# Three of four rotary tiles move to GpSimd, and half of the heads enter the output projection early

### Which function is being tuned?

```python
q, k = _rope(x @ Wq.T), _rope(x @ Wk.T); v = x @ Wv.T
kmean = k.reshape(B, NC, C, H, D).mean(axis=2)           # chunks of 32 keys
gate = einsum('bshd,bnhd->bhsn', q, kmean)               # own chunk kept, 3 more chosen
p = softmax(where(allowed, q k^T * scale, NEG)); o = p v
o = o * rsqrt(mean(o*o) + eps) * w * sigmoid(x @ Wg1.T @ Wg2.T)
x = layernorm(x + o @ Wo.T)
h_e = relu(x @ w1_e + b1_e)     # 2 shared and 16 routed experts, width 176
y = sum over shared (h w2 + b2) + sum over the top 4 (gating_e * (h_e w2_e + b2_e))
x = layernorm(x + (x + y))      # the MoE returns its input plus y
```

### Which lines change?

VectorE keeps the rotation of tile 0. ScalarE copies tiles 1 to 3 from PSUM to SBUF and GpSimd rotates them there. The head transposes and the output projection are split in halves of 128 head columns; the first half's transposes stand before the projection of tile 2. In the router and the experts' first product, the products with the high part of x1 come first, for both halves of the width. The rank rows of the output gate are made in two row groups of 256 tokens, and the chunk gates only for chunks that can be chosen. The first experts' chunk uses PSUM bank 2. VectorE's block of key means goes ahead of the router's gates.

```diff
+PRODUCTS = [(0, 0, 0), (0, 0, 1), (1, 0, 0), (1, 0, 1), (0, 1, 0), (1, 1, 0)]
...
     # tensor: turn
             def turn(b, m, more):
+                pe.wait_ge(dve_rope, b + 1)
+                pe.wait_ge(pool_rope, (NT - 1) * b + 1)
+                transpose_q(b, 0, 2)
                 rank_rows(b)
-                pe.wait_ge(dve_rope, b * NT + 2)
-                transpose_q(b, 0, 2)
                 chunk_means(b, 0, 2)
                 if m is not None:
                     x1_transpose(m)
-                    router(m)
-                    up(m, 0, 0)
-                pe.wait_ge(dve_rope, (b + 1) * NT)
+                pe.wait_ge(pool_rope, (NT - 1) * (b + 1))
                 chunk_means(b, 2, NT)
                 transpose_q(b, 2, NT)
                 if m is not None:
+                    up(m, 0, 0)
                     up(m, 0, 1)
+                    router(m)
                     up(m, 0, 2)
                 chunk_gates(b)
...
     # tensor: end of a turn
+                def heads_out(k):
+                    pe.wait_ge(act_p, (b + 1) * TU + RING)
+                    pe.wait_ge(dve_on, b * (NG // 2) + (k + 1) * NG // 4)
+                    for j in range(NT):
+                        mm = pe.transpose(PS[:, BK_A[k], j * P:(j + 1) * P], eg[:, j, k * P:(k + 1) * P], ident)
+                    mm.then_inc(pe_aT, 1)
...
                 if more:
-                    project(b + 1, 1, NT - 1)
-                pe.wait_ge(dve_on, (b + 1) * (NG // 2))
...
+                    project(b + 1, 1, 2)
+                heads_out(0)
+                if more:
+                    project(b + 1, 2, NT - 1)
+                heads_out(1)
+                project_out(0)
+                project_out(1)
                 if more:
                     project(b + 1, NT - 1, NT)
...
     # scalar
+            def raw_qk(b, j):
+                n = (NT - 1) * b + j - 1
+                act.wait_ge(pe_proj, b * NT + j + 1)
+                act.wait_ge(pool_hp, max(b - 1, 0) * NC + 2)
+                if n >= 2:
+                    act.wait_ge(pool_rope, n - 1)
+                nc.scalar.activation(qkr[:, n % 2, :], PS[:, j, :], ACT.Copy).then_inc(act_qk, 1)
...
                 for k in range(KT):
+                    if more:
+                        raw_qk(b + 1, k + 1)
                     act.wait_ge(pe_aT, b * KT + k + 1)
...
                 if more:
+                    copy_v(b + 1, 0, 1)
                     stack_high(b + 1, 0, 2)
-                    copy_v(b + 1)
+                    raw_qk(b + 1, 3)
+                    copy_v(b + 1, 1, 2)
...
     # gpsimd
+            def rope(b, j):
+                n = (NT - 1) * b + j - 1
+                pool.wait_ge(act_qk, n + 1)
...
+                nc.gpsimd.tensor_tensor(w, t, sj, ALU.mult)
+                nc.gpsimd.tensor_tensor(o, t, cj, ALU.mult)
+                pool.drain()
+                nc.gpsimd.tensor_tensor(o[:, :, 0, :], o[:, :, 0, :], w[:, :, 1, :], ALU.subtract)
+                nc.gpsimd.tensor_tensor(o[:, :, 1, :], o[:, :, 1, :], w[:, :, 0, :], ALU.add)
+                pool.drain()
+                pool.sem_inc(pool_rope, 1)
+            def turn(b, m, more):
+                if b == 0:
+                    rope(0, 1)
+                    rope(0, 2)
                 settled_wait(pool, pe_pv, b * NG + 2)
                 nc.gpsimd.memset(EQ[:, :, :, CR:HW].bitcast(F32), 0.0)
                 nc.gpsimd.memset(EK[:, :, :, CR + NCH:HW].bitcast(F32), 0.0)
+                rope(b, 3)
...
                 causal(NG - 1, 1)
+                if more:
+                    rope(b + 1, 1)
+                    rope(b + 1, 2)
...
     # vector: turn
-                rope(b, 2, 3)
                 if m is not None:
                     x1T_parts(m)
-                rope(b, 3, NT)
-                if m is not None:
-                    route(m, b)
+                    block_diagonal(b)
+                    route(m)
...
                 if more:
-                    rope(b + 1, 0, 2)
+                    rope(b + 1)
```

More of the change, by code:

```diff
@@ L118, in build @@
         CENT = sb("CENT", [P, 2, KT, NE], F16)
-        WG2 = sb("WG2", [P, D])[ROW_G1:ROW_G1 + HD, :]
+        WG2 = sb("WG2", [P, D])
         CF = sb("CF", [P, C_W])
@@ L133, in build @@
         ropeb = sb("ropeb", [P, 2 * D])
+        ropew = sb("ropew", [P, 2 * D])
         KB = ropeb[:, :].rearrange("p (k d) -> p k d", k=KT)
@@ L174, in build @@
         GR = sb("GR", [P, S])
-        g1T = GR[ROW_G1:ROW_G1 + HD, :]
+        g1T = sb("g1T", [P, D])[0:ROW_G1 + HD, :]
         gTp = GR[0:GP, 0:S // 2].bitcast(F16)
@@ L180, in build @@
         hr = sb("hr", [P, 2, S])
-        B2F = hr[0:GP, 0, 0:D]
+        qkr = hr
+        B2F = gB[0:GP, 0, 0:D]
         hp = sb("hp", [P, 2, 2, S], F16)
@@ L185, in build, with bank_of @@
         PSH = PS[:, :, :].bitcast(F16)
-        BK_H, BK_Y = (4, 5), 6
+        BK_Y = 6
+        def bank_of(c):
+            return 4 + c % 2 if c else 2
         BK_PV, BK_OT = 4, 5
+        BK_A = (4, 3)
         ident = CF[:, C_ID:C_ID + P]
@@ L217, in build @@
         dve_rope = sem("dve_rope")
+        act_qk = sem("act_qk")
+        pool_rope = sem("pool_rope")
         act_v = sem("act_v")
@@ L282, in build @@
         block = ctx.enter_context(nc.Block())
-        N_CONST, N_SMALL = 4, 4
+        N_CONST, N_SMALL = 4, 5
         @block.sync
@@ L296, in _ @@
             sp.dma_start(UQ[:, 0:FS + FR], w1_v[1]).then_inc(s_w[1], 16)
-            for dst, src in ((WG2, wg2_d), (B2F, b2_d),
+            for dst, src in ((WG2[0:HD, :], wg2_d), (WG2[ROW_G1:ROW_G1 + HD, :], wg2_d), (B2F, b2_d),
                              (WO[:, :, :], wo_d.rearrange("(k p) n -> p k n", p=P)),
@@ L375, in rank_rows @@
                 for k in range(KT):
-                    mm = pe.matmul(PS[ROW_G1:ROW_G1 + HD, BK_Y, :], WA[:, k, 3 * D:QW], xT[:, k, :], start=(k == 0),
-                                   stop=(k == KT - 1), tile_position=(0, ROW_G1))
+                    for r, t in ((0, 0), (ROW_G1, D)):
+                        mm = pe.matmul(PS[r:r + HD, BK_Y, 0:D], WA[:, k, 3 * D:QW], xT[:, k, t:t + D], start=(k == 0),
+                                       stop=(k == KT - 1), tile_position=(0, r))
                 mm.then_inc(pe_g1, 1)
@@ L401, in chunk_gates @@
                 for j, bank in ((1, 3), (2, 0), (3, 1)):
+                    heads = lambda t: t.rearrange("p (h n) -> p h n", n=NCH)[:, :, 0:CPT * (j + 1)]
                     for m in range(KT):
-                        mm = pe.matmul(PS[:, bank, m * D:(m + 1) * D], qT[:, m, j * P:(j + 1) * P], KB[:, m, :],
+                        mm = pe.matmul(heads(PS[:, bank, m * D:(m + 1) * D]), qT[:, m, j * P:(j + 1) * P], heads(KB[:, m, :]),
                                        start=True, stop=True)
@@ L473, in router @@
                 pe.wait_ge(act_x1T, (m + 1) * KT)
-                pe.wait_ge(dve_x1T, (m + 1) * KT)
                 pe.wait_ge(act_g1, min(m + 2, B) if isinstance(m, int) else m + 2)
-                for j in range(NT):
-                    for n, (k, a, c) in enumerate((k, a, c) for k in range(KT) for a, c in ((0, 0), (0, 1), (1, 0))):
+                for n, (k, a, c) in enumerate(PRODUCTS):
+                    if n == 4:
+                        pe.wait_ge(dve_x1T, (m + 1) * KT)
+                    for j in range(NT):
                         mm = pe.matmul(PS[:, BK_Y, j * NE:(j + 1) * NE], x1T[:, a, k, j * P:(j + 1) * P], CENT[:, c, k, :],
-                                       start=(n == 0), stop=(n == 3 * KT - 1))
+                                       start=(n == 0 and j == 0), stop=(n == 5), skip_group_check=True)
                 mm.then_inc(pe_rt, 1)
@@ L509, in up @@
                     pe.wait_ge(act_h, m * NC + c + 1)
+                if c == 0:
+                    pe.wait_ge(act_x1T, m * KT + min(part + 1, KT))
+                    if part == 2:
+                        pe.wait_ge(dve_x1T, (m + 1) * KT)
                 for n in (2 * part, 2 * part + 1):
-                    k, (a, e) = n // 3, ((0, 0), (0, 1), (1, 0))[n % 3]
-                    mm = pe.matmul(PS[0:w, BK_H[c % 2], :], W1[:, a, k, bass.ds(f0, w)], x1T[:, e, k, :],
+                    k, e, a = PRODUCTS[n]
+                    mm = pe.matmul(PS[0:w, bank_of(c), :], W1[:, a, k, bass.ds(f0, w)], x1T[:, e, k, :],
                                    start=(n == 0), stop=(n == 5))
@@ L601, in turn @@
                 pe.wait_ge(dve_cm, (b + 1) * TU + RING)
-                for j in range(NT):
-                    mm = pe.matmul(PS[:, j // 2, (j % 2) * D:(j % 2 + 1) * D], g1T[:, j * P:(j + 1) * P], WG2,
-                                   start=True, stop=True, tile_position=(ROW_G1, 0))
+                for j in (0, 2, 1, 3):
+                    r = ROW_G1 * (j // 2)
+                    mm = pe.matmul(PS[:, j // 2, (j % 2) * D:(j % 2 + 1) * D], g1T[r:r + HD, (j % 2) * P:(j % 2 + 1) * P],
```

(87 more changed lines are left out.)

### What does the profiler show before the change?

The page is one execution under the profiler, slowest core; times in us unless marked ns, Lnnn a source line. Parts: engine busy times, 40 slices in busy tenths (PEclk is TensorE's granted clock), DMA queues, the critical chain, the costliest instruction groups (busy, mean ns, idle before and its releaser), DMA issues.

```text
span 1620.3 us, 30158 instructions
## 1 busy us (share of the span) xinstructions
PE 1422.3 (88%) x11344; PEld 780.2 (48%) x11344; DVE 1239.9 (77%) x3115; ACT 829.2 (51%) x1074; POOL 545.9 (34%) x638
## 2 busy tenths in 40 slices
PE   5588899898998989988998889989899898998597
PEld 3223474435644455534655256443564446553364
DVE  7994779768886788868787787976889678886534
ACT  5309372573627555294634927266462855439221
POOL 4104332253223532244322532235322443215133
PEclk8758899998999999999999989999899998999799
DMA  6000021001110011100210002100111001210031
GB/s 230 1 0 2 27 73 53 20 28 40 65 55 15 14 59 61 40 14 27 67 53 27 27 14 80 53 17 24 46 62 52 14 15 54 59 34 15 14 98 60
DMA packets 42981, 69.20 MB, mean 43 GB/s; under 512 B 5546, under 2 KB 17492, under 8 KB 42580
## 3 DMA queue, kind: packets, MB, share of 16 engines
q1 hardware_dynamic: 42836, 67.28, 13.3%
HBM read 62.80 MB, written 4.46 MB: 42 GB/s over the span
## 4 chain that ended last, share of the span: by engine, by line
PE 46%; DVE 22%; ACT 11%; issue 10%; POOL 6%; DVEq 5%; POOLq 1%; DMA 0%; SPq 0%; ACTq 0%
PE PS L524 11%; PE PS L512 9%; PE PS L654 7%; POOL hp L936 6%; ACT UQ L886 4%; DVE CM L1216 4%; PE PS L441 3%; PE PS L458 3%; ACT hp L769 3%; ACT UK L886 2%; DVE hr L1032 2%; DVEq L1024 2%; PE PS L664 2%; PE PS L411 2%; DVEq L1118 1%
## 5 line engine op out<-in xcount | busy, mean ns | idle before, releaser
L936 POOL TENSOR_TENSOR hp<-hr,hp 128x512 f16<-128x512 f32 (+1 forms) x200 | 236.8, 1184 | 649.9 <-ACT hp L769 618.0
L1216 DVE TENSOR_REDUCE CM<-PS 128x32 f32<-128x1024 f32 x320 | 382.2, 1220 | 44.2 <-PE PS L441 41.5
L524 PE MATMUL PS<-W,hp 128*128 128x256 f16 (+1 forms) x2400 | 316.5, 274 | 34.7 <-POOL hp L936 33.4
L512 PE MATMUL PS<-x1T,W 128*128 128x512 f16 (+1 forms) x1200 | 320.0, 392 | 0.0
L524 PEld LDWEIGHTS PS<-W,hp 128*128 128x128 f16 (+1 forms) x2400 | 213.4, 98 | 129.9 <-POOL hp L936 74.4
L760 ACT ACTIVATE hr<-PS,CF 128x512 f32<-128x512 f32 (+1 forms) x200 | 137.4, 687 | 191.7 <-PE PS L512 182.8
L769 ACT ACTIVATE hp<-hr 128x512 f16<-128x512 f32 (+1 forms) x178 | 112.8, 633 | 231.0 <-DVE hr L1032 228.5
L1032 DVE TENSOR_TENSOR hr<-hr,gB 128x512 f32<-128x512 f32 x176 | 121.0, 687 | 84.3 <-ACT hr L760 80.0
L512 PEld LDWEIGHTS PS<-x1T,W 128*128 128x128 f16 (+1 forms) x1200 | 108.2, 101 | 111.4 <-issue 38.2
L886 ACT ACTIVATE UK<-PS 128x1024 f32<-128x1024 f32 x160 | 151.9, 1031 | 11.0 <-PE PS L458 10.1
L886 ACT ACTIVATE UQ<-PS 128x1024 f32<-128x1024 f32 x160 | 152.3, 1040 | 5.0 <-PE PS L458 3.3
(11 more groups left out here) (144 smaller groups left out, 2005.7 us busy)
## 6 DMA issues: line engine op xcount, KB each, us to landing
gB<-gates SPq DMA_DIRECT2D x64, 256.0 KB, 3.2
gB<-gates SPq DMA_DIRECT2D x32, 224.0 KB, 2.9
gB<-gates SPq DMA_DIRECT2D x32, 192.0 KB, 2.8
gB<-gates SPq DMA_DIRECT2D x32, 160.0 KB, 2.5
xT<-in_xT SPq DMA_DIRECT2D x8, 512.0 KB, 3.8
v<-in_x SPq DMA_DIRECT2D x8, 512.0 KB, 4.1
gB<-gates SPq DMA_DIRECT2D x32, 128.0 KB, 2.9
out<-x1n SPq DMA_DIRECT2D x8, 512.0 KB, 2.9
```

What stands on the lines that cost most here:

```text
L512: mm = pe.matmul(PS[0:w, BK_H[c % 2], :], W1[:, a, k, bass.ds(f0, w)], x1T[:, e, k, :], start=(n == 0), stop=(n == 5))
L524: mm = pe.matmul(PS[:, BK_Y + j // 2, (j % 2) * D:(j % 2 + 1) * D], hp[0:w, slot, a, j * P:(j + 1) * P], W2[0:w, e, bass.ds(c, 1), :].rear ...
L936: nc.gpsimd.tensor_tensor(hp[0:w, slot, 1, :], hr[0:w, slot, :], hp[0:w, slot, 0, :], ALU.subtract).then_inc(pool_hp, 1)
L1216: nc.vector.tensor_reduce(dst, src, AX.X, ALU.max).then_inc(dve_cm, 1)
```

### How fast was the old version?

| what | value |
|---|---|
| device time, median of 3 | 1626.87 us |
| profiled execution, its own time | 1622.07 us |
| its span in the trace | 1620.3 us |
| busy: TensorE, VectorE | 1422.3 us (88%), 1239.9 us (77%) |
| busy: ScalarE, GpSimd | 829.2 us (51%), 545.9 us (34%) |
| chain of waits: TensorE, VectorE, ScalarE, issue, GpSimd | 46%, 22%, 11%, 10%, 6% |
| mean granted TensorE clock | 0.935 of full speed |

### What did the forecast say?

One long VectorE chain around each batch boundary was taken to set the time, with TensorE waiting at both ends. 1626.9 + 7 (+1 us at seven boundaries) + 6 (start) gave about 1640 us, between 1612 and 1662.

### Did it help?

Change in run time: +3.8%.

The changed kernel took 1686.97 us (median of 4 runs, 1685.88 to 1688.19) against 1627.17 us for the kernel before: a ratio of 1.0376, 95% interval 1.0361 to 1.0391, so about 60 us slower. The forecast was 1640 us, with a range up to 1662.

The account below looks back on a forecast made before the run.

Parts of the forecast that it names:

- the gain: Each batch boundary: three rotations off VectorE's chain and half the output projection run early, worth 2 to 3 us.
- The blocking: Batch boundaries: VectorE operations with two SBUF inputs stand still while GpSimd runs one; heads 3 us later, router 2 more.
- one term right: Last head normalization steps: GpSimd's rotation of tiles 1 and 2 lies on them, making heads some 3 us later.
- one term in the wrong place: Behind the layernorm: the third rotation pushes GpSimd's low-part work onto the router, 2 us or so more.
- the sum: Whole kernel: net +1 us at each of seven boundaries and 6 at the start, 1626.9 + 7 + 6, about 1640 us.
- The start: Program start: three serial GpSimd rotations after the W1 pass move the first gate means, at 34.83 us, by about 6.
- The prediction's way to a gain: Boundaries: VectorE slips small operations between GpSimd's, each boundary keeps 2.6 us, the start is hidden: 1609 us; chance of faster 0.30.

### Why was the prediction wrong?

The prediction was 1640 us, and 1686.97 were measured. The main cause of the 60 us lost is two separate costs at each batch boundary, larger together than the gain. GpSimd's rotations read SBUF and stop VectorE's small operations: with zeros written in their place the changed kernel took 1641.44 us instead of 1686.97. And the router, moved behind the key means and the first expert products, comes late and leaves TensorE idle (4.88 us at the boundary shown): with the router alone back in its old place it took 1650.89 us. With both taken out it took 1609.67 us, under the 1627.3 us of the kernel before.

**The gain came out near its number, in part by luck.** The prediction gave the shorter VectorE chain and the split output projection 2 to 3 us per boundary. With both costs out a turn took 188.81 us against 191.16, 2.35 us less. But the layernorm of that kernel still took 9.21 us instead of 6.43, with its TENSOR_SCALAR operations waiting for GpSimd's memsets; all other stretches together gained about 5 us. The split has little part in it: with the split kept, all four rotations on VectorE and the old orders of ScalarE and the router, the stretch with the projection took 7.17 us against 7.29.

**The blocking was the right mechanism, with one term right, what follows from it left out, and one term in the wrong place.** It was to delay the heads by 3 us, and did: beside the rotations the normalization took 11.13 us, beside zeros 8.07. Not foreseen was what follows. At the boundary shown TensorE then idled 3.19 us, and the granted clock was 0.50 (1.2 GHz in place of 2.4) in the first 3.39 us of the projection: its 16 products took 5.30 us instead of 3.72, or 3.62 with zeros. Half of 3.39 us is 1.70, so the clock alone accounts for the 1.68 us between 5.30 and 3.62. GpSimd's low parts (the rotated rows less their float16 copies) were to be pushed onto the router for 2 us more. They met the layernorm, behind the third rotation: 10.84 us instead of 6.43, with operations on four elements at 0.91 us beside a GpSimd product of 1.04, instead of 0.16, and the four that normalize the rows, which read one tensor each, at 3.55 us instead of 1.38 beside the low parts. The router's own chain grew no longer (7.16 against 7.86 us).

The Trainium skill, page "SBUF — State Buffer", section "Who interferes with whom", says that a VectorE instruction with two SBUF inputs contends with a GpSimd instruction that reads SBUF and not with one that only writes it. The traces agree with that rule: 0.92 to 0.98 us beside a multiplication, 0.19 us beside a memset.

**The step that failed outright is the sum, which had no term for the router's new place.** The prediction names the router as a link of VectorE's chain and as a place where GpSimd gets in the way, but counts its new place at nothing without a reason. The new order puts about 4.7 us of TensorE work ahead of the router, at a granted clock of 0.50 behind a layernorm in which TensorE was busy for 4.32 of 10.80 us, and leaves little to fill the wait for the gates. Moving the router back took 3 us off the way to it, 2.3 us off the rest of the turn and 0.3 us off the projection, and cost 0.55 us in the router's chain. With the router late and a wait of 4.88 us the clock granted in the next five microseconds was 0.69, and six expert products took 2.21 us instead of 1.47; with the router ahead the wait was 0.44 us and the clock 1.00. A turn took 194.93 us in place of 200.03, 5.1 us less.

The sum was also added up wrongly. Costs of 3 and 2 us less a gain of 2 to 3 us make +2 to +3 us per boundary, and the prediction took +1; with its own terms it would have said 1647 to 1654 us. A turn in fact took 8.87 us more: 11.2 us for the two costs together, less 2.35.

**The start held.** It was to cost 6 us, as GpSimd would rotate the first batch's tiles late. GpSimd began its rotations only at 22.90 us, after the W1 pass; the key means' block came at 40.19 us instead of 34.83, and the first batch's last outputs 4.9 us later (174.8 against 169.9). With zeros it stayed so (175.4); with the rotation back on VectorE it was 169.6.

**The prediction's way to a gain** was that VectorE slips its operations between GpSimd's. It gets in one or two per GpSimd operation: five of the normalization's in the 3.63 us of one rotation, where alone they follow each other every 0.27 us.

One more run warns against reading one undo as the whole answer. With the rotation back on VectorE and all else kept, the kernel still took 1681.05 us: ScalarE's new order then put GpSimd's low parts on the layernorm (9.89 us), and the router, which in the new order follows the last rotation, began on VectorE 10.94 us after the layernorm instead of 6.17. With ScalarE's order and the router's place undone too it took 1620.93 us. In each of three pairs of kernels that differ in the router's place, the old place was faster: by 50.6 us with the rotation on VectorE, by 36.1 with it on GpSimd and by 31.8 with zeros in its stead.

What stays open is the full cost of the rotation: the zeros take GpSimd's time as well, and their memsets hold up the layernorm (9.21 us instead of 6.43), so the 45.5 us that they brought back may leave a part of it out.

### What carries over to other kernels?

Before work goes to GpSimd, list which VectorE operations will run beside it: here a dependent chain of small two-input operations moved on by one or two links per GpSimd operation, and links of 4 and of 32 elements per partition both took 0.91 to 0.98 us. When an order is changed, ask what TensorE has left to do in the wait behind the moved piece; here the work put ahead of the router made it 3 us late, and the slower clock behind the unfilled wait took 2.3 us more. Undo parts in pairs as well as alone when one part was arranged around another.

### What did the runs show of the hardware that was not expected?

A GpSimd memset leaves VectorE's two-input operations alone (0.16 to 0.19 us), but not its TENSOR_SCALAR ones, which have one input: such an operation on 128x4, 0.17 us alone, took 1.39 us beside a memset of 1.80 us and ended with it (769.43 against 769.40). BATCH_NORM_STATS2, which also has one input, was not held up (1.41 us for four beside memsets, 1.40 before). The Trainium skill, page "SBUF — State Buffer", section "Who interferes with whom", says that copies, casts and tensor_scalar operations can run in a mode that takes the port pair shared with GpSimd; for the TENSOR_SCALAR this trace agrees.

GpSimd waits as well: at the start its first product of the third rotation took 2.58 us instead of 1.04, beside a 3.62 us VectorE pass over W2 with two SBUF inputs.
